# Reordering the stages of a pipelined attention and feed-forward stack, with two VectorE operations replaced

## What was changed

It alters the order of the work in the stacks on all five engines, and three operations. On VectorE, the rotation is split into its cosine and its sine product, which are placed apart; the denominators come first in a step; the affine step of the norm (`gain`) leaves its place behind `normalise` and comes after the maxima, as a scalar_tensor_tensor with the offset broadcast, where a tensor_scalar was; the guard of the norms is a maximum over pairs (each sum beside a constant 1e-24) where a tensor_scalar was; maxima and their subtraction come before the inverse norms. On ScalarE, the exponential of the first tile comes before the gelu, and values come out before the attention's output. The gelu begins with its third chunk, which lies in the upper bank of ps[2], and the second tile's projection goes into that bank once that chunk is read. On TensorE, the key product comes before the spread of the roots. On GpSimd, the carried keys come before the table, and the scaled probabilities before the sum of the rotated queries. The diff, with contexts cut and without the declarations of n2 and of the semaphore gel_upper:

```diff
...
         self.nc.gpsimd.memset(self.vA[:, 1, :], 0.0)
+        self.nc.gpsimd.memset(self.n2[:, :, :], 1e-24)
...
                         load_x(p + 1, e)
-                    if e == 1 and S3[e]:
-                        sp.wait_ge(oT_sb, T - 1)
+                    if S3[e]:
+                        sp.wait_ge(o_mm, T - 1)
                     sp.dma_start(vB[WIN:P, e, :], vA[0:P - WIN, e, :]).then_inc(vB_dma, 16)
...
                     if FP and e == 1:
-                        wait(pe, gel_done, G - 2)
+                        wait(pe, gel_upper, G - 2)
                     for hp in range(HP):
-                        mm = nc.tensor.matmul(ps[2][:, 0:P], w_o[:, Lo % 2, hp, :], oT[:, hp, :],
+                        mm = nc.tensor.matmul(ps[2][:, e * CH:e * CH + P], w_o[:, Lo % 2, hp, :], oT[:, hp, :],
                                               start=(hp == 0), stop=(hp == HP - 1))
...
                         pe.wait_ge(zb_done, T - 2)
+                    if FP and e == 1:
+                        pe.wait_ge(gel_done, G - 2)
                     if FP and e == 0:
...
                 if e == 0:
+                    if S1:
+                        key_product()
                     if FP:
                         spread_roots()
-                    if S1:
-                        key_product()
                     if S2:
...
                     wait(act, h_done, G - 3)
-                    for j, (f0, fn) in enumerate(FCH):
-                        last = nc.scalar.activation(gel[0:fn, j, :], ps[2][0:fn, j * PAIR:j * PAIR + PAIR], ACT.Gelu,
+                    for j in (2, 0, 1):
+                        fn = FCH[j][1]
+                        part = nc.scalar.activation(gel[0:fn, j, :], ps[2][0:fn, j * PAIR:j * PAIR + PAIR], ACT.Gelu,
                                                     bias=b1c[0:fn, Lf, 1, j:j + 1])
-                    last.then_inc(gel_done, 1)
+                        if j != 0:
+                            part.then_inc(gel_upper if j == 2 else gel_done, 1)
...
                     queries_out()
-                if S1:
-                    query_squares()
-                if S2:
-                    keys_out()
-                if S1:
-                    key_squares()
-                if S3:
-                    weights_out()
                 if e == 0:
-                    if FS:
-                        centred_squares()
+                    if S2:
+                        keys_out()
                     if S1:
-                        norm_roots()
+                        query_squares()
+                        key_squares()
                     if S3:
-                        output_out()
-                    if S1:
-                        values_out()
-                    if FP:
-                        gates()
-                else:
+                        weights_out()
                     if S1:
...
                         output_out()
+                    if S2:
+                        exponentials()
+                    if FP:
+                        gates()
+                    if FS:
+                        centred_squares()
+                else:
+                    if S1:
+                        query_squares()
+                    if S2:
+                        keys_out()
+                    if S1:
+                        key_squares()
+                    if S3:
+                        weights_out()
+                    if S1:
+                        norm_roots()
                     if FS:
                         deviations()
-                if S2:
-                    exponentials()
+                    if S1:
+                        values_out()
+                    if S3:
+                        output_out()
+                    if S2:
+                        exponentials()
...
-            def rotate(x, slot, T, e, done):
+            def turn_cos(x, slot, e):
...
                                         cos.to_broadcast([P, HEADS, DH]), ALU.mult)
+
+            def turn_sin(x, slot, e, done):
+
                 half = DH // 2
...
-                def rotate_queries():
+                def queries_cos():
                     dve.wait_ge(q_mm, T + 1)
...
                     wait(dve, q_n, T)
-                    rotate(0, 3, T, e, q_rot)
+                    turn_cos(0, 3, e)
+
+                def queries_sin():
+                    turn_sin(0, 3, e, q_rot)
...
                     nc.vector.tensor_tensor(xm[:, :], xc[:, :], ps[2][:, CH:CH + PAIR], ALU.mult).then_inc(xm_done, 1)
+
+                def gain():
                     dve.wait_ge(xm_done, G - 2)
                     wait(dve, hg_mm, G - 3)
-                    nc.vector.tensor_scalar(xn[:, :], xm[:, :], lng[:, Lf:Lf + 1], lnb[:, Lf:Lf + 1],
-                                            ALU.mult, ALU.add).then_inc(xn_done, 1)
+                    nc.vector.scalar_tensor_tensor(xn[:, :], xm[:, :], lng[:, Lf:Lf + 1],
+                                                   lnb[:, Lf:Lf + 1].to_broadcast([P, PAIR]), ALU.mult, ALU.add
+                                                   ).then_inc(xn_done, 1)
...
                     nc.vector.tensor_reduce(ssum[:, :], heads(prob[:, e, :]), AX.X, ALU.add).then_inc(sum_done, 1)
+
+                def inverse_denominators():
                     dve.wait_ge(sum_done, T - 1)
...
-                def rotate_keys():
+                def keys_cos():
                     dve.wait_ge(k_mm, T + 1)
                     wait(dve, k_n, T)
-                    rotate(1, 1, T, e, k_rot)
+                    turn_cos(1, 1, e)
+
+                def keys_sin():
+                    turn_sin(1, 1, e, k_rot)
...
                                                        own(g.za, h, pt * PAIR + (1 - e) * P, P),
-                                                       ps[2][h * HALF:h * HALF + HALF, 0:P], ALU.add)
+                                                       ps[2][h * HALF:h * HALF + HALF, e * CH:e * CH + P], ALU.add)
                     last.then_inc(zb_done, 1)
...
                     dve.wait_ge(q_sq, T + 1)
-                    nc.vector.tensor_reduce(n2[:, 0:HEADS], heads(sq[:, 0, :]), AX.X, ALU.add).then_inc(q_n2, 1)
+                    nc.vector.tensor_reduce(n2[:, 0:HEADS, 0], heads(sq[:, 0, :]), AX.X, ALU.add).then_inc(q_n2, 1)
                     dve.wait_ge(k_sq, T + 1)
-                    nc.vector.tensor_reduce(n2[:, HEADS:2 * HEADS], heads(sq[:, 1, :]), AX.X, ALU.add
+                    nc.vector.tensor_reduce(n2[:, HEADS:2 * HEADS, 0], heads(sq[:, 1, :]), AX.X, ALU.add
                                             ).then_inc(k_n2, 1)
+
+                def guard_norms():
+                    dve.wait_ge(q_n2, T + 1)
                     dve.wait_ge(k_n2, T + 1)
-                    nc.vector.tensor_scalar(nx[:, :], n2[:, :], 1e-24, None, ALU.max).then_inc(n_max, 1)
+                    nc.vector.tensor_reduce(nx[:, :], n2[:, :, :], AX.X, ALU.max).then_inc(n_max, 1)
...
-                if S1:
-                    rotate_queries()
                 if e == 0:
-                    if FP:
-                        normalise()
                     if S3:
...
                     if S1:
-                        rotate_keys()
+                        queries_cos()
+                        keys_cos()
+                        queries_sin()
+                    if S3:
+                        inverse_denominators()
+                    if FP:
+                        normalise()
+                    if S1:
+                        keys_sin()
                     if S4:
...
                         centre()
+                    if S1:
+                        guard_norms()
+                    if S2:
+                        maxima()
+                        subtract_maxima()
+                    if FP:
+                        gain()
+                    if S1:
+                        inverse_norms()
+                        scale_queries()
                 else:
+                    if S3:
+                        denominators()
+                    if S1:
+                        queries_cos()
                     if FP:
                         gate()
+                    if S1:
+                        queries_sin()
                     if S3:
-                        denominators()
+                        inverse_denominators()
                     if S4:
...
                     if S1:
-                        rotate_keys()
+                        keys_cos()
+                        keys_sin()
                         norms()
-                if S2:
-                    maxima()
-                if S1:
-                    inverse_norms()
-                if S2:
-                    subtract_maxima()
-                if S1:
-                    scale_queries()
-                if e == 1:
+                        guard_norms()
+                    if S2:
+                        maxima()
+                        subtract_maxima()
```

(27 more changed lines are left out.)

## The computation

```python
def attn_layer(x, Wqkv, qs, ksc, Wo):          # x: 2048 x 128, HEADS = 16, DIM_HEAD = 64
    q, k, v = jnp.split(x @ Wqkv, 3, -1)
    q, k, v = (sh(q), sh(k), sh(v))            # split into heads
    q = l2norm(q) * qs                         # t / max(norm(t), 1e-12)
    k = l2norm(k) * ksc
    q = q * cos * scale + rotate_half(q) * sin * scale
    k = k * cos * inv + rotate_half(k) * sin * inv
    out = local_attention(q, k, v)             # windows of 32, each sees itself and the one before
    return out.transpose(0, 2, 1, 3).reshape(b, n, INNER) @ Wo

def ffn_layer(x, g, bln, W1, b1, W2, b2):
    xn = (x - mu) / jnp.sqrt(var + 1e-05) * g + bln
    a, gate = jnp.split(xn @ W1 + b1, 2, -1)
    return a * jax.nn.gelu(gate, approximate=False) @ W2 + b2

for i in range(DEPTH):                         # DEPTH = 6
    x = attn_layer(shift_tokens(x), Wqkv[i], q_scale[i], k_scale[i], Wo[i]) + x
    x = ffn_layer(shift_tokens(x), ln_g[i], ln_b[i], W1[i], b1[i], W2[i], b2[i]) + x
```

## Baseline

| | |
|---|---|
| time, median of 3 runs | 4350.95 us (4348.88 to 4365.84) |
| the profiled execution | 4350.86 us, span 4349.1 us |
| TensorE busy | 3911.3 us, 90% of the span |
| VectorE busy | 3562.5 us, 82% |
| ScalarE busy | 3124.5 us, 72% |
| GpSimd busy | 2112.6 us, 49% |
| mean granted TensorE clock | 0.971 of full speed |

### Profiler output for the unedited kernel

How to read it: one execution, slowest core, us unless ns; L and a number is a source line. 1 busy time by engine, 2 the same in 40 slices (tenths; PEclk the granted TensorE clock), 3 DMA queues, 4 the chain that set the end, 5 groups by cost and what they waited for, 6 DMA issues and landing times. The chain is left out here.

```text
span 4349.1 us, 104157 instructions
## 1 busy us (share of the span) xinstructions
PE 3911.3 (90%) x42696; PEld 2746.8 (63%) x42696; DVE 3562.5 (82%) x4401; ACT 3124.5 (72%) x4047; POOL 2112.6 (49%) x1197
## 2 busy tenths in 40 slices
PE   5899999999999999966888869999999999999997
PEld 4577777777777777642333346777777777777775
DVE  4788888888888888846777468888888888888884
ACT  1677777777777777722666647777777777777774
POOL 1655555555555555510000046555555555555552
PEclk8999999999999999976999989999999999999998
DMA  2111111111111111101010021111111111111110
GB/s 85 53 38 33 58 33 48 44 33 53 38 33 58 33 34 34 32 34 36 26 34 29 15 82 52 33 53 39 33 58 33 40 52 33 52 40 33 34 33 20
DMA packets 96176, 177.74 MB, mean 41 GB/s; under 512 B 19708, under 2 KB 62200, under 8 KB 93944
## 3 DMA queue, kind: packets, MB, share of 16 engines
q1 hardware_dynamic: 93784, 172.53, 13.1%
q10 hardware_dynamic: 2080, 0.79, 0.1%
HBM read 54.38 MB, written 4.26 MB: 13 GB/s over the span
## 5 line engine op out<-in xcount | busy, mean ns | idle before, releaser
L1025 POOL TENSOR_TENSOR f_rot<-f_rot 128x1024 f32<-128x1024 f32 x192 | 452.7, 2358 | 489.7 <-DVE f_rot L838 489.7
L1038 POOL TENSOR_TENSOR f_kn<-f_rot,f_ny 128x1024 f32<-128x1024 f32 x192 | 367.3, 1913 | 618.4 <-DVE f_ny L913 618.4
L833 DVE TENSOR_TENSOR f_rot<-f_ps,f_tab 128x1024 f32<-128x1024 f32 x384 | 464.4, 1209 | 191.0 <-PE f_ps L474 148.5
L1033 POOL TENSOR_TENSOR f_rot<-f_rot 128x1024 f32<-128x1024 f32 x192 | 454.7, 2368 | 137.9 <-DVE f_rot L838 137.9
L1543 ACT ACTIVATE ca_pt<-ca_ps 128x256 f32<-128x256 f32 (+3 forms) x928 | 328.4, 425 | 241.1 <-PE ca_ps L1568 153.7
L1029 POOL TENSOR_TENSOR f_prob<-f_prob,f_sinv 128x1024 f32<-128x1024 f32 x192 | 365.5, 1903 | 213.7 <-DVE f_sinv L876 213.7
L838 DVE TENSOR_TENSOR f_rot<-f_ps,f_tab 128x1024 f32<-128x1024 f32 x384 | 465.6, 1212 | 0.0
L743 ACT ACTIVATE f_aT<-f_ps 64x1024 f32<-64x1024 f32 x384 | 390.8, 1018 | 95.3 <-PE f_ps L565 88.0
L736 ACT ACTIVATE f_sq<-f_ps 128x1024 f32<-128x1024 f32 x192 | 196.9, 1025 | 361.7 <-DVE f_rot L838 361.7
L1717 DVE TENSOR_REDUCE ca_mpart<-ca_ps 128x1 f32<-128x1024 f32 (+7 forms) x384 | 338.3, 908 | 130.8 <-PE ca_ps L1584 66.8
L717 ACT ACTIVATE f_qT<-f_ps 64x1024 f32<-64x1024 f32 x384 | 389.3, 1014 | 68.1 <-PE f_ps L482 65.9
(11 more groups left out here) (175 smaller groups left out, 8380.2 us busy)
## 6 DMA issues: line engine op xcount, KB each, us to landing
f_vB<-f_vA SPq DMA_DIRECT2D x192, 384.0 KB, 3.6
f_vB<-f_vA SPq DMA_DIRECT2D x192, 128.0 KB, 3.4
f_w_qkv<-in_Wqkv SPq DMA_DIRECT2D x12, 1536.0 KB, 8.5
f_xst<-za SPq DMA_DIRECT2D x192, 64.0 KB, 1.8
f_w_o<-in_Wo SPq DMA_DIRECT2D x12, 512.0 KB, 5.1
f_w<-in_W SPq DMA_DIRECT2D x12, 341.0 KB
f_rope<-in_rope SPq DMA_DIRECT2D x2, 1536.0 KB, 12.4
parts_scratch<-ca_part SPq DMA_DIRECT2D x6, 512.0 KB, 2.6
```

The lines of the kernel that those rows point to most:

```text
L833: nc.vector.tensor_tensor(rot1[:, x, :].rearrange("p (h d) -> p h d", d=DH), src, cos.to_broadcast([P, HEADS, DH]), ALU.mult)
L1025: nc.gpsimd.tensor_tensor(rot1[:, 0, :], rot1[:, 0, :], rot2[:, 0, :], ALU.add).then_inc(q_add, 1)
L1033: nc.gpsimd.tensor_tensor(rot1[:, 1, :], rot1[:, 1, :], rot2[:, 1, :], ALU.add).then_inc(k_add, 1)
L1038: nc.gpsimd.tensor_tensor(heads(kn[:, e, :]), heads(rot1[:, 1, :]), each_head(ny[:, HEADS:2 * HEADS]), ALU.mult).then_inc(k_n, 1)
```

## On the chip

The kernel now needs 3.4% less time.

The changed kernel takes 4206.0 us (median of four, 4204.85 to 4206.25) against 4349.91 us; the ratio is 0.9661, with a 95% interval of 0.9643 to 0.9679. The time forecast was 4,212 us.

A forecast was written before the change was run, and what follows sets the result against it. The prediction took TensorE to bound the stacks; of 1.76 us of named waits per pair it counted 1.45 as won, 96 x 1.45 = 139 us, so 4,351 - 139 = 4,212 us, range 4,165 to 4,295.

The forecast's parts named there:

- The limit: In the stacks, TensorE is the bound, busy 377.4 of 400 us; VectorE is next, busy 354.7.
- The size: Over the stacks' 96 pairs, 1.45 us per pair is won: 139 us off 4,351, so 4,212 us.
- The first wait: Weight transposes wait for GpSimd's scaled probabilities, 0.9 us; inverse denominators coming about 1 us earlier should close it.
- both of the prediction's terms: TensorE's two named waits, 1.76 us per pair, and the deduction for a later gelu and waiting projection, leaving 1.45.
- The second wait: The key product waits for VectorE's gate, 0.9 us; denominators before the rotation should close most of it.
- The way to the other side: Exponential and table load ahead of the gelu delay projection and gate: 0.6 us lost per pair, about 4,410 us; slower 0.06.

## Review

### Why the prediction was right in its time and wrong in two of its steps

The main cause: TensorE sets the pace of the two stacks, and once per pair of tiles it stood idle in two places for some 0.9 us each: in the first tile ahead of the transposes of the attention weights, and in the second tile ahead of the key product, which waits for VectorE's gate. Both times VectorE was late: the norm's affine step, held up by GpSimd for 1.8 us, and the sine product of the queries stood ahead of what TensorE waited for. The changed order closed both waits, so that a pair takes 34.89 us where it took 36.33, and 96 pairs x 1.44 us = 138 of the 144 us won. TensorE's busy time in 400 us rose from 377.4 to 396.8 us, with a granted clock of 1.00 in both.

- **The limit: right. The size: right, in part by luck.** The prediction counted 1.76 us of named waits per pair, took 0.31 off because the gelu comes later and the output projection may wait for it, and got 1.45; 1.44 was measured, and 4206.0 us against the 4,212 forecast. In the pairs shown, the time from one start to the next on TensorE fell from 2.99 to 2.02 us between the scores and the weight transposes, and from 3.01 to 2.07 between the projection and the key product: 1.91 us together. Of this, 0.26 was lost again where the projection follows the query transposes (0.87 to 1.13 us), and 0.20 at the first feed-forward product (the starts of its two halves are 1.49 us apart instead of 1.40, and the next query product follows the second after 1.40 instead of 1.29). That makes 1.45. So both of the prediction's terms were too small, and the errors cancelled.

- **The first wait: closed as forecast, but by another path and for another reason.** The prediction said that the weight transposes wait for GpSimd's scaled probabilities, and that the affine step of the norm is dear as a tensor_scalar (2.23 us) and cheap as an operation with three operands (0.42), which frees 1.7 us. Both steps failed. In the kernel before, the transposes start 0.10 us behind VectorE's addition of the attention's output and 0.81 us after GpSimd is done; the row that names GpSimd is misleading. The affine step stands ahead of that addition in VectorE's program, and of the denominators too, so that its delay reached TensorE all the same. And the operation is not what is dear. With only the operation replaced in the kernel before, the step took 2.32 us on the mean and the kernel 4370.68 us, 0.37% more (interval 0.19 to 0.54). With only the place changed, and the old operation kept, the step took 0.40 us, the wait ahead of the transposes vanished and the kernel took 4265.04 us against 4352.1, 2.05% less by the ratio of the runs. The failed comparison: the price of 0.42 us was read from the gate, as a third of 1.25 us for three instructions that overlap (one takes 0.47). The gate reads PSUM and one SBUF tensor, and most of it ran beside a GpSimd addition without being held. The affine step reads SBUF alone and stood beside a GpSimd addition of 2.36 us; it ended 0.15 us after that addition. What looked like a slow operation was time spent held up by GpSimd.

- **The second wait: right that it closes, and only in part why.** The prediction had the denominators move out of the way, so that the gate follows the gelu at once. The gate does follow the gelu: in the pair shown the gelu ends at 1027.95 us and the gate starts at 1028.04. But in the kernel before, the denominators came behind the gate; what stood ahead of it was the sine product of the queries, 1.21 us, which now comes behind it. The first tile's exponential, now ahead of the gelu, lets the denominators run while VectorE waits for the query product. With this order undone on both engines in the changed kernel, TensorE waited 1.05 us per pair for the gate again and the kernel took 4297.49 us, 91 us more. Which of the two moves counts for how much was not tried.

- **The shares do not add up.** The place of the affine step alone gave 87 us, undoing the second tile's order cost 91, and the whole change gave 144. A wait's named length is not its price either: 1.05 us of named wait per pair lengthened the pair by 0.81 us there. The other moves (GpSimd's order, the first tile's key product ahead of the spread of the roots, the wait ahead of the DMA of the values) were not tried alone.

- **What the prediction left out: two terms on VectorE.** It said that rotations, reductions and the guard keep their work. Scaling the queries fell from 2.07 to 1.22 us per tile, because it now starts just before GpSimd's scaling of the keys, which rose from 1.90 to 2.94 us in turn. That is 1.7 us per pair, as much as the affine step gave, and it was worth nothing: with the old order of the two the kernel took 4210.47 us (ratio to the kernel before 0.9670, against 0.9661), since VectorE then only waits less for the exponential. The guard was worth much: as a tensor_scalar in the new order it took 1.73 us beside GpSimd's addition in the first tile and 1.05 in the second, and the kernel 4279.91 us, 74 us more. In the kernel before, the same guard took 0.18 us, as the addition was over or nearly so when it ran. That the forecast came out without this term is luck: the change happened to replace that operation as well.

- **The way to the other side did not come.** The prediction feared that the exponential and its table load ahead of the gelu would hold up the projection and the gate. They do make the gelu later. It is the upper-bank order that hides most of it: with the gelu in the order of its chunks and the projection waiting for all of them, the projection waited 0.81 us and the kernel took 4251.96 us, 46 us more.

### What to carry to other kernels

A row that names one instruction as the cause of a wait may name the wrong one where several are waited for: compare the start with the end of each of them. Here the named one had been done for 0.81 us, and the true one for 0.10. A long duration of a small VectorE instruction may be a wait that the trace books as busy time: look at what GpSimd does in the same microseconds, and compare with the same instruction elsewhere, before the operation is blamed. Then move the instruction to where GpSimd is idle, or take a form that is not held, as the reduction here. Time freed on an engine counts only if it lies ahead of a wait of the engine that sets the pace: of two equal savings on VectorE, one closed a wait and gave 2%, the other only made the engine wait longer for the exponential.

### What the runs showed of the hardware

Of VectorE and GpSimd, the one that starts second can be held until the first is done, and the held time is shown as busy. This was seen for VectorE's tensor_tensor, tensor_scalar and scalar_tensor_tensor with all inputs in SBUF, beside GpSimd instructions that read SBUF. VectorE's affine step ended 0.15 us after the GpSimd addition under way (tensor_scalar; 0.40 us long with GpSimd idle) or 0.29 us after (scalar_tensor_tensor; 0.48), and the guard 0.04 us after (0.18). The reductions, and the gate with one input in PSUM, were not held. The guard of the kernel before, the gate's neighbour on GpSimd there (the gate ran from 1028.31 to 1029.56), and the reduction of the changed kernel inside an addition:

```profile
1018.51 0.18 DVE L899 TENSOR_SCALAR f_nx<-f_n 128x32 f32<-128x32 f32 x1
...
1028.47 2.36 POOL L1025 TENSOR_TENSOR f_rot<-f_rot 128x1024 f32<-128x1024 f32 x1 [2.53 <-DVE f_rot L838]
```

```profile
1017.63 2.37 POOL L1083 TENSOR_TENSOR f_rot<-f_rot 128x1024 f32<-128x1024 f32 x1
...
1018.30 0.21 DVE L931 TENSOR_REDUCE f_nx<-f_n 128x32 f32<-128x64 f32 x1
```

Started first, VectorE holds GpSimd: scaling the queries took 1.22 and the keys 2.94 us, the other way round 2.07 and 1.90, the two lines of the changed kernel being:

```profile
1021.60 1.23 DVE L957 TENSOR_TENSOR f_qn<-f_rot,f_ny 128x1024 f32<-128x1024 f32 x1
...
1021.64 2.94 POOL L1088 TENSOR_TENSOR f_kn<-f_rot,f_ny 128x1024 f32<-128x1024 f32 x1 [1.64 <-DVE f_ny L945]
```

The Trainium skill, page "SBUF — State Buffer", section "Who interferes with whom", says that "Issue order, not op shape, decides who blocks", that a VectorE instruction with two SBUF inputs contends with a GpSimd instruction that reads SBUF, and that a reduction does not contend on trn2. The runs agree on each: two lengths for either engine by who started first, 2.36 us for the scalar_tensor_tensor beside the addition, and 0.22 us for the guard as a reduction beside it.

TensorE's busy time is not all work. In the changed kernel 99.2% of 34.89 us are 34.6 us per pair; with the affine step alone moved it was 387.1 of 400 at 35.37 us, or 34.2 us per pair, for the same matmuls. In the changed kernel's pair the projection, the second half of the first feed-forward product and the query product behind it start 0.46 us later in all, after what precedes them, than in the kernel before. Some 0.4 us per pair of its busy time is therefore likely to be waiting that the rows do not name.
